# Last pass of a graph kernel: ScalarE computes deviations ahead of the copies of scatter targets

**Profiler page.** How to read it: one execution, slowest core, us unless ns; L and a number is a source line. 1 busy time by engine, 2 the same in 40 slices (tenths; PEclk the granted TensorE clock), 3 DMA queues, 4 the chain that set the end, 5 groups by cost and what they waited for, 6 DMA issues and landing times. The chain is left out here.

```text
span 4690.3 us, 70841 instructions
## 1 busy us (share of the span) xinstructions
PE 2199.9 (47%) x10111; PEld 1354.3 (29%) x10111; DVE 2821.4 (60%) x12909; ACT 2012.8 (43%) x4945; POOL 2545.9 (54%) x2627
## 2 busy tenths in 40 slices
PE   6885554777777466555556555222233311111000
PEld 4664443444444243333333333111111100000000
DVE  7777778887777466555555565533344455555443
ACT  6886664665555244333333333244433311111332
POOL 5554443555555565555555555355455566666555
PEclk9998887999989677667666766555555555555555
DMA  2202332555555344333333333365544421222221
GB/s 100 72 18 69 82 81 53 152 161 159 162 162 156 98 93 92 81 85 87 82 86 86 84 90 75 71 145 142 142 124 129 116 52 48 51 50 51 58 57 43
DMA packets 775244, 439.41 MB, mean 94 GB/s; under 512 B 546657, under 2 KB 654120, under 8 KB 775085
## 3 DMA queue, kind: packets, MB, share of 16 engines
q1 hardware_dynamic: 505364, 237.54, 19.7%
q0 software_dynamic: 82944, 84.52, 9.1%
q10 hardware_dynamic: 186902, 117.03, 8.6%
HBM read 261.53 MB, written 179.97 MB: 94 GB/s over the span
## 5 line engine op out<-in xcount | busy, mean ns | idle before, releaser
L1078 POOL DMA_INDIRECT nd_M<-nd,at_M x400 | 392.1, 980 | 512.4 <-issue 492.2
L937 POOL DMA_INDIRECT rec<-rec_sb,pos x392 | 390.1, 995 | 333.7 <-issue 323.5
L1715 POOL DMA_INDIRECT out_x<-res_L,to_L x392 | 387.9, 989 | 290.3 <-ACT res_L L1744 158.6
L1535 ACT ACTIVATE node_H<-node_H,mean,M2n 125x64 f32<-125x64 f32 x800 | 291.1, 429 | 450.2 <-issue 403.8
L1105 PE MATMUL back_M<-ident,sums_M 128*128 128x128 f32 x784 | 275.2, 451 | 389.2 <-issue 386.0
L1083 POOL DMA_INDIRECT pair_M<-x_ext,at_M x400 | 379.0, 948 | 122.0 <-issue 122.0
L855 PE MATMUL gps<-table,hiT 125*128 125x400 bf16 x1568 | 346.1, 370 | 168.9 <-DVE picked L789 143.4
L1105 PEld LDWEIGHTS back_M<-ident,sums_M 128*128 128x128 f32 x784 | 195.8, 307 | 484.7 <-issue 484.7
L1514 POOL DMA_INDIRECT rows_H<-x,at_H x200 | 189.4, 947 | 213.7 <-issue 167.4
L537 POOL DMA_INDIRECT rows_y<-in_x,at_y x196 | 188.1, 960 | 210.8 <-ACT edge_x L564 145.8
L1197 ACT ACTIVATE row_M<-u_M,shift_M,rstd_M 128x64 f32<-128x64 f32 x392 | 140.6, 429 | 369.5 <-DVE shift_M L1316 272.9
(11 more groups left out here) (301 smaller groups left out, 7274.8 us busy)
## 6 DMA issues: line engine op xcount, KB each, us to landing
tab<-far_sum_M ACTq DMA_DIRECT2D x196, 256.0 KB
hibc_f<-dst_hi_rows SPq DMA_DIRECT2D x98, 256.0 KB
hibc<-hi_rows SPq DMA_DIRECT2D x98, 256.0 KB
srcbc<-src_rows SPq DMA_DIRECT2D x98, 256.0 KB
x_ext<-wide SPq DMA_DIRECT2D x100, 231.0 KB
wide<-in_x SPq DMA_DIRECT2D x100, 224.0 KB
chunk_M<-in_x SPq DMA_DIRECT2D x100, 224.0 KB
node_H<-in_x ACTq DMA_DIRECT2D x100, 224.0 KB
```

Source lines behind the costliest of these rows:

```text
L937: pool.indirect_dma_start(out=d.rec, out_offset=bass.IndirectOffsetOnAxis(ap=pos[:, s, j:j + 1], axis=0), in_=rec[:, s, j, :], in_offset=N ...
L1078: pool.indirect_dma_start(out=nd[:, s, j, :], out_offset=None, in_=d.nd, in_offset=bass.IndirectOffsetOnAxis(ap=at[:, s, j, 0:1], axis=0), ...
L1535: last = act.activation(node[:, s, j], node[:, s, j], ACT.Identity, scale=k.M2n[:, col], bias=k.mean2[:, col])
L1715: pool.indirect_dma_start(out=d.out, out_offset=bass.IndirectOffsetOnAxis(ap=to[:, s, j:j + 1], axis=0), in_=res[:, s, j, :], in_offset=No ...
```

**Timings so far.**

| | us |
|---|---|
| time, median of three (lowest to highest) | 4699.69 (4685.56 to 4710.04) |
| the profiled execution: time | 4692.02 |
| the profiled execution: span | 4690.3 |
| last pass, from ScalarE's first copy of targets to the last scatter's issue | 3739.8 to 4679.1 |

**Computes.**

```python
edge_index = jnp.stack([src, dst])
x = _layernorm(x + _L0_gnn_ref(x, W, b, edge_index), axis=-1)
x = _layernorm(x + _L1_gnn_ref(x, edge_index, W1, b1, W2, b2), axis=-1)

# _L1_gnn_ref: a polynomial of degree 5 in the normalised adjacency
coeffs = jax.nn.softmax(W2 @ h + b2)          # h from mean and deviation of x
result = coeffs[0] * x
tx = x
for k in range(1, 6):
    tx = jax.ops.segment_sum(norm[:, None] * tx[col], row, num_segments=N)
    result = result + coeffs[k] * tx

# _layernorm
m = jnp.mean(x, axis=axis, keepdims=True)
v = jnp.var(x, axis=axis, keepdims=True)
return (x - m) / jnp.sqrt(v + eps)
```

**Modification.** On ScalarE alone, the order of three steps in the last pass is changed. In the rounds with gathers the copy of targets was at lag 0, with the deviation behind it, and the result at lag 1; now the deviation is at lag 3, and the copy and the result are at lag 4. Relative to the deviation of group v, which waits for VectorE's variance, the copy was that of group v (ahead of the deviation) and is now that of group v-1 (behind it, right ahead of result v-1). In the rounds without gathers, a copy stood ahead of each group's deviation, with the four results behind all of them; now the four deviations come first, and each copy stands right ahead of its result. The lags also change which part of ScalarE's list lies in the loop and which before and behind it. No work is added or removed.

```diff
             more, n, end = rounds_more(act), rounds(act), rounds_end(act)
-            staggered(act, more, NS, (0, target), (0, deviation), (1, result))
+            staggered(act, more, NS, (3, deviation), (4, target), (4, result))
             with act.Fori(n, end) as i:
                 for s in range(NS):
-                    target(i, s)
                     deviation(i, s)
                 for s in range(NS):
+                    target(i, s)
                     result(i, s)
```

**Effect.** About level: a run takes 0.33% more time than it did.

The changed kernel takes 4717.52 us (median of 42, 4689.4 to 4745.5) against 4701.56 us for the kernel before beside it (42, 4670.03 to 4729.79). The ratio is 1.0033 with a 95% interval of 1.0019 to 1.0046: slower, by 16 us, where 52 us faster was forecast. The profiled execution took 4705.35 us, its span 4703.6 us.

The account below looks back on a forecast made before the run. The prediction took ScalarE's order, waiting for the last scatter's landing, to bound the rounds without gathers, and GpSimd with VectorE close behind to bound them afterwards. 4700 - 58 + 5 = 4647 us; predicted 4648, between 4625 and 4678 us.

Parts of the forecast that it names:

- the circle through the landing: Rounds without gathers: targets' copy awaits the last scatter's landing, delaying results and next round; 2.91 us a round available.
- I expect some 10.7 us a round: 24 x 2.4 = 58 us gained: In the 24 rounds without gathers: a round falls from 13.13 to some 10.7 us, GpSimd alone allowing 10.2 us.
- The rounds with gathers, 5 us dearer: Rounds with gathers: the copy ahead of the result delays it up to 0.20 us; up to 10 us, likelier 5 us.
- The way to the other side: Without gathers VectorE's round grows to 13 us, no gain; with gathers 100 results come 0.20 us later: 4720 us; slower 0.03.

**Why the prediction was wrong.**

**The main cause.** The change lets GpSimd scatter two rounds, 16 scatters, without a break, and VectorE's next round of `y` then falls into the second half of that burst. There a semaphore that VectorE raises for its own next instruction comes late. Lateness here is what such a hand-over takes beyond its usual spacing of 0.07 to 0.31 us. It was 3.6 us in the mean from 12 us into a burst on (the longest idle time was 5.66 us), and in the changed kernel at most 0.28 us in the first 4 us. From `y` to the moments it rose from 0.2 to 89.8 us over the 24 rounds without gathers. The third round of results is therefore not ready when the 16 scatters are out, and GpSimd idles 7.4 us beyond its usual 0.30 us for two rounds, where it idled 2.9 us for one: 81.3 us in all against 67.0 us. That is 14.3 of the 14.8 us that these rounds lost in the trace, beside 16 us between the medians. The strongest evidence is the changed kernel with one wait added, which keeps GpSimd from a new round until the last scatter has landed: rounds of 12.1 us in place of pairs of 27.9, no late moments, and 4660.97 us against 4689.01 us for the kernel before beside it (ratio 0.9949). With VectorE's steps grouped, so that none waits for the one just issued, the same order took 0.9965 of it.

**What SyncE's loads add.** With the new order and no loads in these rounds, the pairs stayed, but the 24 rounds took 311.9 us in place of 326.1 us; the old order took 310.7 us without loads and 311.3 us with them. So the long bursts undid the gain by themselves, and the net loss of 15 us needed the loads too, as far as one execution of each without loads can tell.

**That ScalarE's order closed the circle through the landing: right.** The copies' waits for landings fell from 160.7 to 4.0 us, and every other round now takes 10.3 us, the 8 x 1.28 us of GpSimd alone. With the loads removed and the old order kept, VectorE's lateness fell from 86.4 to 3.0 us and the round stayed at 13.1 us, so VectorE's pauses were not what bounded the kernel before; ScalarE's copies still waited 150.3 us for landings.

**"I expect some 10.7 us a round: 24 x 2.4 = 58 us gained": the step that failed.** Two rounds take 27.9 us where two of before took 26.3, and the 24 rounds came out 15 us longer: the term was a loss of 15 us. The prediction took it that VectorE would nearly keep up with GpSimd. It added VectorE's pauses as it found them (1.6 us a round before the shifts, "and elsewhere too, probably more") to 6.1 us of work. Those pauses were 3.6 us a round in all before (86.4 us in 24 rounds), and even with all of them the sum, 9.7 us, stays within GpSimd's 10.2 us. They became 6.8 us (163.7 us): of the 27.9 us of a pair, VectorE is busy for 11.7 us and late for 13.6 us. They could not be carried over: before, ScalarE's first result released VectorE's `y` within 1 us of the start of GpSimd's burst, and all four `y` and moments were done in the first 3 us of it, where next to nothing is late. The wait that the change removes was also what kept VectorE in step with the quiet part of GpSimd's rhythm. The rows that told of it stood in the timeline of before: moments with no idle time ahead of them early in a burst (4512.25 us), a shift with 1.18 us late in it (4507.86 us).

**The rounds with gathers, 5 us dearer: not found.** Their stretch took 620.0 to 630.3 us in five kernels with the new order there and 624.2 to 630.5 us in three with the old; with the old order there and the new one only behind, the kernel was as slow (ratio 1.0044) as with both (1.0033). The copy that was to lengthen the way to the result shows no cost above this scatter of several microseconds; one of 5 us would not stand out from it.

**The way to the other side.** That VectorE's pauses would bring its own round to 13 us was named, with 4720 us, close to the 4717.5 us measured, and slower had a chance of 0.03. The mechanism went the right way, but the closeness of the number is luck. It put no loss on the rounds without gathers, which lost 15 us; all of its 20 us were the later results in the rounds with gathers, of which nothing was found.

**What was tried and fell.** That SyncE's loads make the new pattern: without them in these rounds 152.7 of 163.7 us of lateness stayed. That the scattered rows' bytes do: with 0.11 in place of 5.30 MB moved, 158.1 us stayed; as many packets ran, though, so the handling of packets is not ruled out. That VectorE's two-operand instructions are themselves held off from SBUF: the 22 second instructions of a `y`, with two operands and no signal to wait for, that ran 12 to 20 us into a burst started at most 0.20 us after the first, while the moments behind them waited 3.6 us in the mean.

**What stays open.** How GpSimd's scatters delay VectorE's semaphores is not settled, nor whether the signal itself is late or a completion ahead of it that the trace does not show; nor why in bursts of eight it takes loads as well (86.4 us of lateness with them, 3.0 without) while in bursts of 16 it doesn't. That lateness grows with the length of the burst is shown by where it falls in the traces and by the run with the added wait, but the length of a burst was not varied by itself.

**What to carry to other kernels.**

A wait that looks like waste may also keep two engines in step: before taking it away, see what the others do during it, and into which part of the neighbour's work they will move. A pause measured in one phase of a rhythm is not a constant of the instruction; ask where in the rhythm it was measured. Where instructions of one engine wait for the one just issued, put other groups' work between them, and look at the trace for bursts and long gaps that alternate: here a pair of 27.9 us was a round of 10.3 and one of 17.6 us.

**What the hardware showed that was not expected.**

VectorE's semaphore from one instruction to the next, usually seen within the spacing of 0.07 to 0.31 us from start to start, arrived up to 5.7 us later while GpSimd issued indirect DMAs one after another. ScalarE gets VectorE's signals late as well: with VectorE's steps grouped, the way from the variance to the square root took 1.8 us (median of 56 waits, 4 to 8 us into a burst) where 0.04 us is usual. In the same kernel ScalarE's signals reached VectorE in 0.03 us in all 54 waits. Of VectorE's instructions only those that wait for a signal were late. The groups of VectorE's instructions in the changed kernel, 4366 to 4694 us (count | busy, mean ns | idle before), say so:

```profile
L1800 DVE SCALAR_TENSOR_TENSOR y_L<-own_L,Dc_L,row_L 128x64 f32<-128x64 f32 x184 | 43.0, 275 | 11.6 <-ACT res_L L1744 6.1 <-issue 5.5
L1815 DVE BATCH_NORM_STATS2 st_L<-y_L 128x6 f32<-128x64 f32 x184 | 32.4, 218 | 92.7 <-DMA own_H<-tab 66.4 <-issue 15.6 <-DVE y_L L1800 8.7
...
L1821 DVE TENSOR_TENSOR both_L<-st_L 128x2 f32<-128x2 f32 x92 | 14.2, 154 | 0.0
L1822 DVE TENSOR_TENSOR total_L<-st_L 128x2 f32<-128x2 f32 x92 | 14.2, 154 | 0.0
```

L1821 and L1822 have two operands in SBUF and wait for no semaphore of the instruction just ahead: no idle time in 92 of each. But none of them ran later than 6 us into a burst that was still going on, so the second `y` of each pair (L1800, two operands, no wait) says more: 22 of these started 12 to 20 us into a burst, at most 0.20 us after the first, and took at most 0.30 us. L1815 has one operand and does wait: 92.7 us. The Trainium skill, in "SBUF — State Buffer", section "SBUF: two separate sides", says that VectorE and GpSimd share a pair of ports under an exclusive lock, which an instruction of VectorE with two operands in SBUF needs against a GpSimd operation that reads SBUF, and that the one that comes second is blocked. If issuing a scatter is such an operation, the two-operand instructions should have been held off; the trace shows nothing of that: their durations and starts are unmoved, and the signals are what is late.

SyncE slowed down together with VectorE. In these rounds 96 of its instructions before, and 137 after, took over 0.6 us each, also register moves that are usually over in 0.03 us, and VectorE's late instructions mostly started together with one of SyncE: 93 of 100 in the changed kernel within 0.06 us, where 30% of VectorE's other instructions do (SyncE at 4526.62 and 4528.76, VectorE at 4526.67 and 4528.80). The Trainium skill, in "Perfetto Trace Analysis", section "DMA Instruction — HWDGE (DVE, Sync)", says that the block which makes descriptors for such loads is shared by the sequencers of VectorE and SyncE. The old order agrees with a tie of that kind (lateness 86.4 us with loads, 3.0 us without), the new order without loads (152.7 us) can't be explained by it.
